# Reordering a four-engine WKV and FFN kernel: unit halves in every group, residuals over ScalarE and GpSimd, a last output in token halves

## The chip, the cores and the metric

The kernel runs on one core of a Trainium2 chip. The time is the device time of one launch in microseconds (us), as the median of several runs. One further execution was recorded by the hardware profiler, and every row below is from it.

## The reference

The inputs are 16 sequences of 128 tokens with 256 channels. A layer norm of x gives the keys k, a second tensor `ctx` gives the values v, and a WKV recurrence runs over the tokens of each channel. Its result is added to x. A second layer norm feeds a gated FFN with 704 inner channels and ternary weights, and its result is added too:

```
k = layernorm(x);  y = wkv(time_decay, time_first, k, ctx)
x1 = x + y
n = layernorm(x1)
g = (n @ gate_w.T) * gate_s;  u = (n @ up_w.T) * up_s
out = x1 + ((silu(g) * u) @ down_w.T) * down_s
```

All data is float32.

## The kernel before

The 16 sequences are worked in 8 units of 2 sequences (256 tokens, `UT`). Two units form a group of 512 tokens (`GT`), and there are 4 groups. Units 0 to 7 belong to groups 0 to 3 by twos.

**Front of a unit.** VectorE takes the statistics (`stats1`, `aggr1`), ScalarE makes the reciprocal deviation (`rstd1`, two small activations) and the exponentials `ek` (`expk`), and GpSimd makes the bias (`bias1`) and, for units 0 to 3, the products with v (`weigh`). TensorE transposes both to channels (`e_T`, `p_T`). VectorE runs two scans (`scan_e`, `scan_p`) and forms denominator and numerator (`denom`, `numer`). From unit 4 on VectorE multiplies by v after the transpose (`mulp`). ScalarE inverts the denominator by a logarithm and an exponential (`log_den`, `recip`), and GpSimd multiplies (`divide`) and adds to x (`add_y`), after `first` has added the first token's values.

**Second norm of a unit.** TensorE transposes back to tokens (`x1_T`), VectorE takes statistics (`stats2`, `aggr2`), GpSimd makes the reciprocal deviation with a power (`rstd2`; for units 0 and 1 ScalarE does that, `rstd2a`), ScalarE applies it (`norm2`), TensorE transposes to channels (`n_T`), ScalarE writes the high part (`high_n`) and VectorE the low part (`low_n`) of a pair in fp32r. All these transposes pass through one PSUM bank, `ps_x`.

**FFN of a group.** The 704 inner channels are 5 full tiles and a half tile; chunk number n is 6 * group + tile, so n runs from 0 to 23. `gate(n)` and `up(n)` are products of 4 matmuls each (two channel halves, high and low part) into a ring of 3 PSUM slots. A slot is freed when ScalarE has run `silu(n)` on a gate product, or VectorE `gated(n)` on an up product. ScalarE then writes the high part `hh` (`high_h`), GpSimd the low part `hl` (`low_h`), and `down(n)` adds 4 matmuls to `ps_d`. In the half tile gate and up share one slot; its parts are written by `high_h` and `low_rest`, and `down` has 2 matmuls. `finish(g)` on VectorE adds the residual, and SyncE stores it. `warm(k)` runs matmuls of no use to the result; `count` and `publish` pick between exact and raw weights.

Only in group 0 are the first three slots filled by unit halves (256 columns): `gatea` and `upa` for the first unit, `gate` and `up` for the second. ScalarE needs another table for the silu than for logarithm and exponential, so `tables` (L374) is a table load at each change.

The order of work on each engine is a list of calls written out by hand; each engine runs its list in order and waits on semaphores. These lines choose where work goes:

```
HALVED = 3
HIGH_POOL = ()
FIN_ACT = ()
RSTD_POOL = ()
```

SyncE issues all loads first (their order is the same in both kernels), then waits for each residual and issues its store.

Of the kernel before, what the change touches and what calls it, by code (L numbers as in the profile page):

```python
# [5 lines left out]
ALU = mybir.AluOpType  # L6
# [51 lines left out]
def build(nc, x_tok, x_ch, v_tok, v_ch, w_gu, w_d, vecs, out_ch):  # L58
    with ExitStack() as ctx:
# [166 lines left out]
        def _(sp):  # L226
# [23 lines left out]
            for g in range(GROUPS):  # L250
                for c in range(CC):
                    if g in FIN_ACT:
                        sp.wait_ge(s_res, FIN_ACT.index(g) + 1)
                    else:
                        sp.wait_ge(s_fin, CC * (g - len([i for i in FIN_ACT if i < g])) + c + 1)
                    sp.dma_start(out_ch[c * P:(c + 1) * P, g * GT:(g + 1) * GT],
                                 xc[:, c, g * GT:(g + 1) * GT]).then_inc(s_out, 16)
            sp.wait_ge(s_out, 16 * GROUPS * CC)

        @block.gpsimd  # L260
        def _(pool):
# [104 lines left out]
            rstd2(3); bias1(7); low_h(4); divide(4); add_y(4); rstd2(4); divide(5); add_y(5); low_h(6); low_h(7)
            rstd2(5); low_h(8); first(3); divide(6); add_y(6); low_h(9); low_h(10); rstd2(6); divide(7); add_y(7)
            low_h(12); low_h(13); rstd2(7); low_h(14); low_h(15); low_h(16); low_h(18); low_h(19); low_h(20)
            low_h(21); low_h(22)

        @block.scalar
        def _(act):
# [116 lines left out]
            rstd1(0); expk(0); elift_(); rstd1(1); expk(1); rstd1(3); log_den(0); expk(2); recip(0); wcheck(0)  # L489
            log_den(1); recip(1); wcheck(1); wcheck(2); log_den(2); recip(2); expk(3); rstd2a(0); rstd1(5); rstd2a(1)  # L490
            norm2(0); norm2(1); expk(4); high_n(0); log_den(3); high_n(1); expk(5); recip(3); tables(SILU); silu(0)
            silu(1); high_h(0); norm2(2); silu(2); high_h(1); silu(3); high_h(2); high_n(2); silu(4); high_h(3)
            silu(5); tables(LN_EXP); log_den(4); rstd1(7); high_h(4); recip(4); norm2(3); expk(6); high_n(3); expk(7)
            log_den(5); high_h(5); recip(5); tables(SILU); silu(6); silu(7); norm2(4); high_h(6); silu(8); high_n(4)
            high_h(7); silu(9); tables(LN_EXP); log_den(6); recip(6); high_h(8); norm2(5); tables(SILU); silu(10)
            high_n(5); high_h(9); silu(11); high_h(10); silu(12); high_h(11); tables(LN_EXP); log_den(7); recip(7)
            tables(SILU); silu(13); norm2(6); silu(14); high_n(6); high_h(12); silu(15); high_h(13); high_h(14)
            high_h(15); silu(16); norm2(7); silu(17); high_n(7); high_h(16); high_h(17); silu(18); silu(19)
            high_h(18); silu(20); high_h(19); silu(21); high_h(20); high_h(21); silu(22); silu(23); high_h(22)
            high_h(23)  # L500

        @block.vector
        def _(dve):
# [38 lines left out]
            def mulp(u):  # L542
# [44 lines left out]
            def numer(u):  # L587
# [64 lines left out]
            def finish_c(c):  # L652
# [3 lines left out]
                residual(GROUPS - 1, c)  # L656

            lift_(); stats1(0); aggr1(0); stats1(1); stats1(2); decay_(); aggr1(1); aggr1(2); stats1(3); scan_e(0)
            aggr1(3); denom(0); scan_p(0); scan_e(1); numer(0); denom(1); scan_p(1); scan_e(2); numer(1); denom(2)
            stats1(4); stats1(5); stats2(0); aggr1(4); aggr1(5); aggr2(0); stats2(1); publish(); aggr2(1); scan_e(3)  # L660
            scan_p(2); denom(3); numer(2); stats1(6); low_n(0); scan_p(3); low_n(1); numer(3); stats2(2); mulp(4)
# [187 lines left out]
```

## Time and profile before

| what | value |
|---|---|
| median of 3 runs | 104.97 us (104.68 to 105.11) |
| the profiled execution | 104.98 us |
| its span | 103.2 us |
| TensorE matmuls busy | 90.4 us (88%) |
| VectorE busy | 79.9 us (77%) |
| ScalarE busy | 78.2 us (76%) |
| GpSimd busy | 67.0 us (65%) |

The span is what the profiler recorded from the first to the last instruction; 1.8 us of the time lie outside it. In the rows PE is TensorE, PEld its weight loads, DVE VectorE, ACT ScalarE, POOL GpSimd, SPq the issue of DMAs by SyncE. L728 and the like are lines of the kernel before.

### The profile page before, as it was taken

The numbers are of one execution on the slowest core, as the hardware profiler recorded it, in microseconds if no ns is written. First come the engines' busy times: TensorE is split into PE (matmuls) and PEld (weight loads), VectorE is DVE, ScalarE is ACT, GpSimd is POOL, SyncE is SP. The second block draws the span as 40 slices with busy tenths as digits, with TensorE's granted clock in tenths as the row PEclk, the third lists the DMA queues.
The fourth block names the chain that finished last, engine by engine and source line by source line (L and its number), as shares of the span: only waits on it lengthen the run. The fifth ranks groups of instructions, "written<-read, shape, count | busy, mean of one in ns | idle before, by whom it ended". The sixth has DMA issues, their size and how long they took to land.

```text
span 103.2 us, 1646 instructions
## 1 busy us (share of the span) xinstructions
PE 90.4 (88%) x478; PEld 73.8 (71%) x478; DVE 79.9 (77%) x169; ACT 78.2 (76%) x136; POOL 67.0 (65%) x96
## 2 busy tenths in 40 slices
PE   3928989876699999996999999999999999999930
PEld 3917978854497778874788887887888878888610
DVE  1798499989998999899999998999962706543450
ACT  4273979999998779999999999999959634655300
POOL 2016627898999999896299779917899701764500
PEclk9997699999999999999999999999999999999995
DMA  1999999998000000000004000000500000410005
GB/s 39 338 345 389 389 368 375 365 381 318 17 0 0 0 0 3 0 0 6 0 0 181 22 0 0 6 3 0 193 10 0 0 0 0 177 36 0 0 27 189
DMA packets 6475, 10.78 MB, mean 104 GB/s; under 512 B 576, under 2 KB 3648, under 8 KB 6336
## 3 DMA queue, kind: packets, MB, share of 16 engines
q1 hardware_dynamic: 6320, 10.62, 28.5%
q8 instruction: 6, 0.10, 0.4%
q10 hardware_dynamic: 144, 0.03, 0.3%
q14 instruction: 5, 0.04, 0.1%
HBM read 8.55 MB, written 2.10 MB: 103 GB/s over the span
## 4 chain that ended last, share of the span: by engine, by line
PE 26%; POOL 23%; ACT 16%; issue 15%; DVE 7%; DMA 5%; SPq 2%; POOLq 2%; DVEq 1%; ACTq 0%
PE ps_f L728 16%; POOL hl L346 11%; DMA vt<-v_tok 5%; POOL xc L311 4%; PE ps_d L745 4%; ACT ek L405 4%; POOL yk L305 2%; ACT L374 2%; POOL vt L289 2%; ACT nt L434 2%; PE ps_f L756 2%; ACT rden L414 2%; ACT rden L419 2%; SPq L228 2%; ACT xh L445 2%
## 5 line engine op out<-in xcount | busy, mean ns | idle before, releaser
L728 PE MATMUL ps_f<-xh,wgu_r 128*128 128x512 f32 (+1 forms) x94 | 36.4, 392 | 0.7 <-DVE xl L616 0.4
L728 PE MATMUL ps_f<-xl,wgu_r 128*128 128x512 f32 (+1 forms) x94 | 35.1, 378 | 0.0
L346 POOL TENSOR_TENSOR hl<-h,hh 128x512 fp32r<-128x512 f32 x20 | 25.7, 1302 | 9.3 <-ACT hh L476 9.2
L631 DVE SCALAR_TENSOR_TENSOR h<-ps_f,vec,sil 128x512 f32<-128x512 f32 x20 | 14.9, 745 | 9.2 <-PE ps_f L728 6.1
L728 PEld LDWEIGHTS ps_f<-xh,wgu_r 128*128 128x128 f32 x94 | 17.7, 188 | 5.5 <-issue 1.4
L728 PEld LDWEIGHTS ps_f<-xl,wgu_r 128*128 128x128 f32 x94 | 17.7, 188 | 2.8
L465 ACT ACTIVATE sil<-ps_f,vec 128x512 f32<-128x512 f32 x20 | 13.7, 688 | 4.0 <-PE ps_f L728 3.7
L745 PE MATMUL ps_d<-hh,wd_r 128*128 128x512 f32 x40 | 16.3, 407 | 0.1
L476 ACT ACTIVATE hh<-h 128x512 fp32r<-128x512 f32 x20 | 12.5, 630 | 4.5 <-DVE h L631 4.5
L745 PE MATMUL ps_d<-hl,wd_r 128*128 128x512 f32 x40 | 15.7, 393 | 0.0
L756 PE MATMUL ps_f<-ident 128*128 128x128 f32 x84 | 13.4, 322 | 1.6 <-POOL ident L266 1.6
L756 PEld LDWEIGHTS ps_f<-ident 128*128 128x128 f32 x84 | 12.6, 235 | 1.6 <-POOL ident L266 1.6
L305 POOL TENSOR_TENSOR yk<-num,rden 128x508 f32<-128x508 f32 x8 | 10.2, 1281 | 3.6 <-DVE num L593 3.6
L374 ACT ACT_TABLE_LOAD x8 | 10.3, 1283 | 1.3 <-PEq L843 1.2
L558 DVE TENSOR_TENSOR_SCAN sbe<-decay,ps_a 128x512 f32<-128x512 f32 x8 | 9.7, 1212 | 1.8 <-PE ps_a L679 1.7
L311 POOL TENSOR_TENSOR xc<-xc,yk 128x508 f32<-128x508 f32 x8 | 10.3, 1283 | 0.6
L405 ACT ACTIVATE ek<-xt,nb,rs 128x256 f32<-128x256 f32 x16 | 8.7, 593 | 2.4 <-POOL nb L283 2.4
L569 DVE TENSOR_TENSOR_SCAN sbp<-decay,ps_b 128x512 f32<-128x512 f32 x8 | 9.6, 1205 | 0.0
L745 PEld LDWEIGHTS ps_d<-hh,wd_r 128*128 128x128 f32 x40 | 7.5, 188 | 2.2 <-POOL hl L346 0.7
L745 PEld LDWEIGHTS ps_d<-hl,wd_r 128*128 128x128 f32 x40 | 7.5, 188 | 1.3
L679 PE MATMUL ps_a<-ident,ek 128*128 128x128 f32 x32 | 5.2, 286 | 3.4 <-ACT ek L405 3.3
L434 ACT ACTIVATE nt<-ps_x,nb,rs 128x256 f32<-128x256 f32 x14 | 7.1, 558 | 0.9 <-POOL nb L327 0.8
(73 smaller groups left out, 135.0 us busy)
## 6 DMA issues: line engine op xcount, KB each, us to landing
xt<-x_tok SPq DMA_DIRECT2D x8, 256.0 KB, 6.9
xc<-x_ch SPq DMA_DIRECT2D x4, 512.0 KB, 9.8
out_ch<-xc SPq DMA_DIRECT2D x8, 256.0 KB, 2.5
wgu<-w_gu SPq DMA_DIRECT2D x1, 1408.0 KB, 9.4
vc<-v_ch SPq DMA_DIRECT2D x2, 512.0 KB, 9.1
wd<-w_d SPq DMA_DIRECT2D x1, 768.0 KB, 10.9
vt<-v_tok SPq DMA_DIRECT2D x2, 256.0 KB, 5.7
vt<-v_tok SPq DMA_DIRECT2D x1, 512.0 KB, 12.7
```

Of the source, the lines that this page charges most:

```text
L305: nc.gpsimd.tensor_tensor(yk[:, u % 2, :, 1:T], num[:, u % 2, :, 1:T], rden[:, u % 2, :, 1:T], ALU.mult).then_inc(s_y, 1)
L311: nc.gpsimd.tensor_tensor(later(xc, u), later(xc, u), yk[:, u % 2, :, 1:T].rearrange("p (c b) t -> p c b t", c=CC), ALU.add).then_inc(s_x1, 1)
L346: nc.gpsimd.tensor_tensor(hl[:, m, :], h[:, n % HS, :], hh[:, m, :].bitcast(F32), ALU.subtract).then_inc(s_hl, 1)
L374: nc.scalar.preload_act_table_set(name)
L405: last = nc.scalar.activation(ek[:, b, :], xt[:, b, :], ACT.Exp, scale=rs1[:, b:b + 1], bias=nb1[:, b:b + 1])
L465: nc.scalar.activation(sil[:, n % 2, :], f, ACT.Silu, scale=vec[:, V_GS + m:V_GS + m + 1]).then_inc(s_sil, 1)
L476: nc.scalar.activation(hh[:, m, :], h[:, n % HS, :], ACT.Copy).then_inc(s_hh, 1)
L558: nc.vector.tensor_tensor_scan(sbe[:, u % 2, :, :].rearrange("p q t -> p (q t)"), decay[:, :, :].rearrange("p q t -> p (q t)"), ps_a[:, :, ...
L631: nc.vector.scalar_tensor_tensor(h[:, n % HS, :] if m < FULL else up, up, vec[r, V_US + m:V_US + m + 1], sil[r, n % 2, :], ALU.mult, ALU.m ...
L728: last = nc.tensor.matmul(ps_f[:, i % RING, ts], w, a, start=c == 0 and x is xh, stop=c == CC - 1 and x is xl)
L745: last = nc.tensor.matmul(ps_d[:, c, :], wd_r[:, m, cs] if exact else wd[:, m, cs], a if exact else a.bitcast(F32), start=m == 0 and i == ...
L756: nc.tensor.matmul(ps_f[:, RING - 1, 0:P], ident[:, :], ident[:, :], start=True, stop=True)
```

## The change

Nothing of the computation changes. Eight edits go together:

- The first three slots of every group, not of group 0 alone, are filled by unit halves (`HALVED_GROUPS`).
- Chunks 7, 10 and 13 get their high part on GpSimd (`high_h` in GpSimd's list).
- The residuals of groups 0 and 1 are split: ScalarE scales `ps_d` into `dsc` (`settle`), GpSimd adds 512 x 2 columns (`add_res`).
- The first norm's reciprocal deviation of units 4 to 7 is made on GpSimd (`RSTD_POOL`).
- The last store of channel half 1 goes out in two token halves, with its residual in two halves (`finish_d`), and the last matmuls are in the order down(22), down(23), downb(22), downb(23).
- ScalarE takes `log_den(6)` and `log_den(7)` under one table, with 6 table loads in all where there were 8.
- Fewer `warm` matmuls in the front, and `e_T(4)` behind the first halves.
- All lists are in a new order. `JOINT` is empty, so `nd` is never called.

```
-HIGH_POOL = ()
-FIN_ACT = ()
-RSTD_POOL = ()
+HALVED_GROUPS = (0, 1, 2, 3)
+HIGH_POOL = (7, 10, 13)
+FIN_ACT = (0, 1)
+RSTD_POOL = (5, 7)
...
+        def halved(n, part):
+            g, m = divmod(n, MC)
+            return g in HALVED_GROUPS and 2 * m + part < HALVED
...
+            for i, (c, a, b) in enumerate(((0, 0, GT), (1, 0, UT), (1, UT, GT))):
+                sp.wait_ge(s_fin, done + i + 1)
+                store(c, slice(last + a, last + b))
...
GpSimd, new list
+            bias1(0); weigh(0); bias1(1); weigh(1); bias1(3); divide(0); whi(0); whi(1); first(0); add_y(0); divide(1)
+            add_y(1); weigh(2); whi(4); rstd2(0); rstd2(1); bias1(5); whi(2); weigh(3); first(1); divide(2); add_y(2)
+            whi(5); divide(3); whi(3); rstd2(2); low_h(0); add_y(3); first(2); low_h(1); bias1(7); low_h(2); low_h(3)
+            rstd2(3); low_h(4); first(3); divide(4); add_y(4); rstd2(4); divide(5); add_y(5); high_h(7); low_h(6)
+            low_h(7); low_h(8); low_h(9); rstd2(5); high_h(10); low_h(10); divide(6); add_y(6); rstd2(6); divide(7)
+            high_h(13); add_y(7); low_h(12); low_h(13); low_h(14); rstd2(7); low_h(15); low_h(16); add_res(0)
+            add_res(1); low_h(18); low_h(19); low_h(20); low_h(21); low_h(22)
ScalarE, new list
+            rstd1(0); expk(0); elift_(); rstd1(1); expk(1); rstd1(3); log_den(0); recip(0); expk(2); expk(3)
+            wcheck(0); log_den(1); recip(1); wcheck(1); wcheck(2); log_den(2); recip(2); rstd2a(0); rstd2a(1)
+            norm2(0); norm2(1); expk(4); high_n(0); high_n(1); log_den(3); expk(5); recip(3); tables(SILU); silu(0)
+            silu(1); high_h(0); high_h(1); silu(2); norm2(2); silu(3); high_h(2); high_n(2); silu(4); high_h(3)
+            silu(5); tables(LN_EXP); expk(6); log_den(4); high_h(4); recip(4); norm2(3); high_h(5); expk(7); high_n(3)
+            log_den(5); recip(5); tables(SILU); silu(6); silu(7); norm2(4); high_h(6); silu(8); settle(0); high_n(4)
+            silu(9); high_h(8); high_h(9); silu(10); silu(11); tables(LN_EXP); log_den(6); recip(6); norm2(5)
+            high_h(11); high_n(5); log_den(7); recip(7); tables(SILU); silu(12); silu(13); settle(1); norm2(6)
...
TensorE, new list up to group 1 and around the third table change
+                n_T(0); n_T(1); p_T(3); gatea(0); upa(0); gatea(1); gate(0); gate(1); x1_T(2); up(0); e_T(4); up(1)
+                gate(2); up(2); gate(3); up(3); n_T(2); gate(4); gate(5); down(0); x1_T(3); up(4); down(1); e_T(5)
+                down(2); gatea(6); down(3); upa(6); n_T(3); down(4); gatea(7); down(5); x1_T(4); gate(6); gate(7)
+                up(6); e_T(6); up(7); up(8); gate(8); gate(9); n_T(4); up(9); gate(10); down(6); x1_T(5); gate(11)
+                up(10); down(7); e_T(7); down(8); gatea(12); down(9); n_T(5); upa(12); down(10); gatea(13); down(11)
+                gate(12); x1_T(6); gate(13); up(12); up(13); up(14); gate(14); gate(15); n_T(6); up(15); gate(16)
...
+                gate(22); up(22); down(18); gate(23); down(19); down(20); downb(20); down(21); downb(21); down(22)
+                down(23); downb(22); downb(23)
...
+            warm(8); e_T(0); warm(3); p_T(0); warm(5); e_T(1); warm(6); p_T(1); warm(8); e_T(2); warm(4); x1_T(0)
+            warm(3); e_T(3); warm(3); x1_T(1); count(); p_T(2)
```

## Rows read from the trace of the kernel before

**Rows 1.** The page, part 2: 40 equal slices, tenths busy, and granted clock.
```profile
PE   3928989876699999996999999999999999999930
PEclk9997699999999999999999999999999999999995
```

**Rows 2.** Windows: stretch, length, busy by engine, granted clock, DMA share, GB/s.
```profile
5.36:9.00 3.64, 1.33 (x12) 1.14 (x11) 3.34 (x12) 1.70 (x6) 1.71 (x4) 0.99 1.00 350
9.00:12.20 3.20, 3.20 (x15) 3.20 (x16) 2.38 (x6) 2.64 (x7) 1.25 (x5) 0.50 0.99 406
...
21.40:24.98 3.58, 2.49 (x23) 1.94 (x23) 3.22 (x14) 3.38 (x12) 3.24 (x10) 1.00 1.05 381
24.98:28.48 3.50, 2.40 (x16) 1.69 (x16) 3.50 (x9) 3.50 (x8) 3.29 (x4) 1.00 0.16 57
...
32.22:46.50 14.28, 14.25 (x67) 10.92 (x68) 13.26 (x29) 12.49 (x23) 13.45 (x21) 1.00 0.00 1
46.50:48.75 2.25, 1.40 (x10) 0.83 (x9) 2.25 (x6) 2.23 (x5) 1.54 (x2) 1.00 0.02 7
48.75:71.00 22.25, 22.25 (x110) 18.14 (x109) 21.13 (x40) 21.61 (x31) 15.47 (x22) 1.00 0.07 25
71.00:97.32 26.32, 26.27 (x121) 20.88 (x120) 14.61 (x24) 16.71 (x29) 16.69 (x16) 1.00 0.11 41
```

**Rows 3.** Timeline, 23 to 33 us: start, length, engine, line, operation, idle before.
```profile
23.39 0.20 POOL L325 TENSOR_TENSOR mr<-mv,rs 128x2 f32<-128x2 f32 x1
...
23.90 1.02 ACT L434 ACTIVATE nt<-ps_x,nb,rs 128x256 f32<-128x256 f32 x2
...
31.39 1.27 ACT L465 ACTIVATE sil<-ps_f,vec 128x512 f32<-128x512 f32 x2
...
32.22 0.47 PE L728 MATMUL ps_f<-xh,wgu_r 128*128 128x512 f32 x1 [0.20 <-ACT sil L465]
```

**Rows 4.** Timelines of ScalarE and TensorE, 40 to 53 us.
```profile
40.05 0.68 ACT L467 ACTIVATE sil<-ps_f,vec 64x512 f32<-64x512 f32 x1
...
47.77 0.63 PE L679 MATMUL ps_a<-ident,ek 128*128 128x128 f32 x4 [0.85 <-ACT ek L405]
...
51.06 1.44 ACT L465 ACTIVATE sil<-ps_f,vec 128x512 f32<-128x512 f32 x2
...
52.07 0.39 PE L728 MATMUL ps_f<-xh,wgu_r 128*128 128x512 f32 x1
```

**Rows 5.** Groups by line and shape: count, busy us, mean ns, idle before.
```profile
L346 POOL TENSOR_TENSOR hl<-h,hh 128x512 fp32r<-128x512 f32 x20 | 25.7, 1302 | 9.3 <-ACT hh L476 9.2
...
L374 ACT ACT_TABLE_LOAD x8 | 10.3, 1283 | 1.3 <-PEq L843 1.2
...
L323 POOL TENSOR_TENSOR rs<-ve,mhalf 128x2 f32<-128x2 f32 x6 | 4.2, 705 | 0.5
...
L396 ACT ACTIVATE lv<-mv,epsc 128x4 f32<-128x4 f32 x3 | 0.8, 281 | 0.0
L334 POOL CAST wgu_r<-wgu 128x512 fp32r<-128x512 f32 x1 | 0.6, 613 | 0.0
```

**Rows 6.** Timeline: two neighbouring matmuls of unit halves.
```profile
28.83 0.28 PE L728 MATMUL ps_f<-xh,wgu_r 128*128 128x256 f32 x1
...
28.94 0.28 PE L728 MATMUL ps_f<-xl,wgu_r 128*128 128x256 f32 x1
```

**Rows 7.** Timeline, 97 to 103 us: the last chunk, residual and stores.
```profile
97.32 0.50 PE L745 MATMUL ps_d<-hh,wd_r 128*128 128x512 f32 x1
...
98.34 0.62 PE L745 MATMUL ps_d<-hx,wd_r 128*128 128x512 f32 x2
98.85 1.41 DVE L643 SCALAR_TENSOR_TENSOR xc<-ps_d,vec,xc 128x512 f32<-128x512 f32 x2 [1.46 <-PE ps_d L745]
99.62 0.99 SPq L256 DMA_DIRECT2D out_ch<-xc  x2
```

**Rows 8.** DMA issues: count, KB each, median us from issue to landing.
```profile
out_ch<-xc SPq DMA_DIRECT2D x8, 256.0 KB, 2.5
```

More of the change, by code:

```diff
@@ L213, in wait_finished, with wait_num @@
                 eng.wait_ge(s_fin, CC * (g + 1 - len([i for i in FIN_ACT if i < g])))
+        def wait_num(eng, u):
+            if u in JOINT:
+                eng.wait_ge(s_den, u + 1)
+            else:
+                eng.wait_ge(s_num, u + 1 - sum(i < u for i in JOINT))
         def wait_low(eng, n):
@@ L248, in _, with store @@
             load_x(6); load_x(7); load_v(4); load_res(2); load_res(3)
-            for g in range(GROUPS):
+            def store(c, ts):
+                sp.dma_start(out_ch[c * P:(c + 1) * P, ts], xc[:, c, ts]).then_inc(s_out, 16)
+            for g in range(GROUPS - 1):
                 for c in range(CC):
@@ L487, in settle @@
                     nc.scalar.activation(dsc[:, k % 2, c, :], ps_d[:, c, :], ACT.Copy, scale=vec[:, V_DS + c:V_DS + c + 1]).then_inc(s_set, 1)
[L489 to L497, printed above, removed]
@@ L502, in _ @@
+            silu(14); silu(15); high_h(12); high_n(6); silu(16); high_h(14); high_h(15); silu(17); high_h(16)
+            norm2(7); high_h(17); high_n(7); silu(18); silu(19); high_h(18); high_h(19); silu(20); silu(21)
+            high_h(20); silu(22); high_h(21); silu(23); high_h(22); high_h(23)
         @block.vector
@@ L655, in finish_c @@
                 dve.wait_ge(s_tail[c], 1)
[L656 to L661, printed above, removed]
@@ L667, in _, with finish_d @@
[L667 to L669 removed]
+                if c == 0:
+                    residual(GROUPS - 1, c)
+                else:
+                    residual(GROUPS - 1, c, slice(0, UT))
+            def finish_d(c):
+                residual(GROUPS - 1, c, slice(UT, GT))
@@ L715, in product @@
                 if half == 0:
-                    pe.wait_ge(s_xl, 1)
-                elif m == 0 and part == 0:
+                    pe.wait_ge(s_xl, GU * g + 1)
+                elif half == 1 or (m == 0 and part == 0):
                     pe.wait_ge(s_xl, GU * (g + 1))
@@ L782, in downb @@
                     down_(n, exact, (1,))
-                n_T(0); n_T(1); e_T(4); p_T(3); gatea(0); upa(0); gatea(1); x1_T(2); gate(0); gate(1); up(0); up(1)
-                gate(2); gate(3); up(2); up(3); n_T(2); gate(4); gate(5); x1_T(3); down(0); up(4); e_T(5); down(1)
-                down(2); down(3); n_T(3); down(4); e_T(6); x1_T(4); gate(6); up(6); gate(7); down(5); up(7); gate(8)
-                n_T(4); gate(9); up(8); x1_T(5); down(6); up(9); e_T(7); gate(10); gate(11); down(7); n_T(5); up(10)
@@ L794, in _ @@
+                up(16); x1_T(7); gate(17); down(12); gatea(18); down(13); upa(18); down(14); n_T(7); down(15)
+                gatea(19); down(16); gate(18); down(17); up(18); gate(19); up(19); gate(20); up(20); gate(21); up(21)
+                gate(22); up(22); down(18); gate(23); down(19); down(20); downb(20); down(21); downb(21); down(22)
+                down(23); downb(22); downb(23)
             pe.wait_ge(s_ident, 1)
-            warm(8); e_T(0); warm(3); p_T(0); warm(5); e_T(1); warm(8); p_T(1); e_T(2); warm(8); x1_T(0); warm(8)
```

84 lines of the change are left out of this document (42 added, 42 removed).

## The prediction

> **What bounds the kernel now.** I read the 40 slices first, to see which engine is never idle and where the clock is down. TensorE is at nine tenths from slice 11 on, but its clock was down once, early [rows 1]. Then I cut the span into windows at the places where TensorE's stream changes character. From 32.22 to 97.32 us it is busy all but some 1.0 us: 0.03 us idle up to 46.5, 0.85 us between 46.5 and 48.75, next to nothing after that [rows 2]. "Busy" hides the small joints, where a matmul starts late but its predecessor's drain still counts; added up from start to start they are another 1 us in that stretch. So what can change the time is four things: when the dense stream can start, the hole near 47 us, the half-rate clock, and the tail behind the last matmul. Whatever VectorE, ScalarE and GpSimd exchange elsewhere is covered.
>
> The dense stream does not start when the first product may run (28.48) but when slot 0 comes free, which needs `silu(0)`. ScalarE runs without a pause from `norm2(0)` at 23.90 to `silu(0)` at 31.39, 7.49 us, and TensorE's first product behind it starts at 32.22 [rows 3]. `norm2(0)` itself follows GpSimd's `rstd2(0)`, which started at 23.39 [rows 3] and stood behind other work there.
>
> **The change, part by part.** The sum is made against the profiled execution, 104.98 us (span 103.2 and 1.78 around it); the median of the runs is 104.97, so nothing has to be converted.
>
> *Start of the dense stream.* `norm2` twice, `expk(4)`, `high_n` twice, `log_den(3)`, `expk(5)`, `recip(3)` and a table load stand between 23.90 and 31.39 in both lists, so those 7.49 us stay. What moves is `norm2(0)`. In the new GpSimd list `divide(1)` need not wait for `numer(1)`, which VectorE now does earlier, and `weigh(2)` follows `add_y(1)` with only `weigh(2)` and one cast before `rstd2(0)`. I get it some 0.25 us earlier, and ScalarE's `rstd2a(1)` then ends at about the same moment. It could be 0 if that one is late, or 0.4. I take 0.25: silu(0) at 31.15. TensorE has the same six halves, `x1_T(2)` and `e_T(4)` to do before that as it had, so at full clock nothing is lost there. **-0.25.**
>
> *The hole near 47 us.* Between `silu(5)` (40.05) and `silu(6)` (51.06) ScalarE works for the units' fronts and norms without a pause; TensorE is idle 0.85 us for an `ek` in that stretch and reaches `up(7)` at 52.07 [rows 4]. The new list holds the same calls in that stretch less `rstd1(7)`, two small activations of 0.28 and about 0.2 us [rows 5]: 0.5 us less. `gate(4)` and `gate(5)` now run in one piece ahead of `down(0)`, which makes `silu(5)` about 0.55 us earlier. Against that, `rstd1(7)` went to GpSimd, where its power alone is 0.7 us [rows 5], ahead of `low_h(2)`, `low_h(3)` and `rstd2(3)`: `norm2(3)` on ScalarE waits for that last one, by my addition 0.35 us, and TensorE for `norm2(3)` 0.3 us and for `add_y(4)` 0.75 us. Net 0.5 + 0.55 - 0.35 = 0.7 for `silu(6)`; and `up(7)` follows it directly with the halves already in their slots, where before 0.3 us of `down(5)` and joints lay between. **-1.0** for `up(7)` (51.1). Ends: 0 (one more late GpSimd result, the size of one `low_h`, 1.3 us [rows 5], eats it) and 1.4 (the hole and its joints vanish whole).
>
> *Halves in groups 1 to 3.* A half product is 4 matmuls started 0.11 to 0.12 us apart [rows 6]; two halves make 0.93 us where the whole one takes 0.91, the rate of the stretch 48.75 to 71. Nine more products in halves: **+0.15**, between 0 and 0.3.
>
> *Work moved among engines.* GpSimd gains two `add_res`, each twice a 512-wide operation of 1.3 us, three casts of 0.61 us and two powers of 0.7 us [rows 5], some 9 us with the small ones. `add_res` stands behind `low_h(16)` and ahead of `low_h(18)`: queued behind it are the five last low parts, and `down(18)` wants the first of them at about 90 us; GpSimd reaches it at about 87. ScalarE gains four `settle` activations and loses three high parts, four small ones and two table loads of 1.28 us [rows 5]. VectorE loses four residuals. Between 71 and 97 ScalarE is busy 16.7 of 26.3 us and GpSimd the same [rows 2], which is the cover; if it were gone, each late low part costs its lateness. Stores of groups 0 and 1 are issued only at about 85, still far ahead of the last. **0**, up to +0.5.
>
> *Small joints after 71 us.* One of 0.2 us goes with the halves; the one at the last chunk, where `low_h(22)` is late, stays, since gate(23), silu(23) and high_h(22) follow one another as before. **-0.2.**
>
> *Tail.* Now: last matmuls from 98.34, residuals at 98.85 for 1.41, stores issued from 99.62 for 0.99 [rows 7]. With the new order channel half 0 is complete two matmuls earlier, its residual runs beside the rest, and the last piece is half a residual: 99.9 where it was 100.26. The issue gains the same 0.35. A store of 256 KB lands 2.5 us after its issue [rows 8]; half of one can land as late or up to 0.35 us sooner. **-0.4**, between 0.3 and 0.7. The third issue costs nothing, as it waits for its data.
>
> At full clock: 104.98 - 0.25 - 1.0 + 0.15 - 0.2 - 0.4 = **103.3**.
>
> *The clock.* The new TensorE list is thin where it was dense enough. By my addition `p_T(2)` ends near 23.0, `n_T(0)` and `n_T(1)` are four transposes each, and `p_T(3)`, behind `weigh(3)` on GpSimd, comes at 27.65; `e_T(4)`, which filled part of that, stands later. That is 1.3 us of work in 4.65. Before, the same stretch had 2.49 us in 3.58 and 2.40 in 3.50 and kept its clock, while 1.33 us in 3.64 (5.36 to 9.00) was followed by 3.2 us at half rate, the 1.2 of the two levels [rows 2]. The new thin stretch is nearer to the one that lost it, so I expect a fall at 26 or 27 us. The price: in 3.2 to 3.5 us at half rate, partly ahead of the dense stream, TensorE does half its work. If full rate is back at 29.4, `up(1)` starts 0.7 us late; at 31.1, 1.45; at 32.9, 2.3. The waits of 0.3 and 0.75 us before `up(7)` then absorb part, as ScalarE's and GpSimd's work did not slow down. Left are 0.3, 1.0 and 1.9. I take 0.9: **104.2**; I state 104.1, as parts of the stretch may be better filled than in my addition.
>
> The Trainium skill ("TensorE: Matmul & The Clock Gate", Part 1) puts it so: "the default state is throttled, and activity releases the throttle". By that rule the thinner stretch speaks against this change, 104.1 where rows of the engines alone would give 103.3; the trace agrees with it at 9.00 to 12.20, where the granted clock was 0.50 [rows 2].
>
> **The rivals.**
> - *The clock holds* (0.3). For it: each stretch of 3.5 us in the later front kept it so far. Then 103.3, within 103.0 and 103.7.
> - *ScalarE's long stretch without a silu starves the ring* (0.12). One table stretch now holds log_den(6), recip(6), norm2(5), high_h(11), high_n(5), log_den(7), recip(7) between two loads, some 7.5 us from silu(11) to silu(12), and TensorE lives on three halves and downs 7 to 11. In my addition `up(13)` finds its slot free 0.15 us early. If anything feeding it (a low part of 1.3 us, `den(7)`) is late by one operation, TensorE waits 1.2: 104.5 with the clock held, about 105 with the fall.
> - *Slower: half rate lasts into the dense stream* (0.13). Full rate comes back only after dense work, at 33.8: TensorE has then done half of 6.15 us, 3.1 us late, of which 0.8 is absorbed. 103.3 + 2.3 = 105.6. It decides for slower from a return later than about 33.7; earlier ones end below 105.5.
> - *The change only reshuffles* (within the first case): the hole near 47 gives nothing and the tail 0.3, with the fall: 105.
>
> **How the numbers follow.** Likeliest (0.45): faster middle and tail, a clock fall partly absorbed, 104.1, its own range 103.5 to 105.0. Within 0.5% (0.52 us, about what a measurement of this kernel tells from no change) lies 104.45 to 105.5. Faster: 0.3 from the held clock, 0.32 of the likeliest, a little of the third: 0.64. Slower: the slower rival and a rest: 0.14. Same: 0.22. The range 103.1 to 105.2 leaves out the slower rival and little else.
>
> **What would show it.** `silu(0)` near 31.2 and `up(1)` behind it; granted clock under 1 between 26 and 33; `up(7)` near 51 (held) or 52; TensorE with no wait over 0.3 us from there; the last matmuls 1.3 us (held) or 0.4 us (fall) earlier than 98.3; from their end to the end of the span 0.4 us less. The forecast is wrong if the front before 23 us shifts (another transpose or load late), or if GpSimd, now some 9 us fuller, becomes what TensorE waits for.

## The result and the profile after

The changed kernel took 106.56 us in the median of ten executions (105.49 to 109.19), beside 105.14 us for the kernel before. The ratio is 1.0147 with a 95% interval of 1.0081 to 1.0212: **slower, by about 1.5 us** (0.9 to 2.2). Forecast were 104.1 us and a range that ended at 105.2. Executions more than 1.5% above the fastest of their kernel are left out of all ratios, so that a ratio can differ from the quotient of the medians beside it.

The profiled execution of the changed kernel took 106.12 us, with a span of 104.3. I follow the delay against the kernel before, from one place to the next:

| start of | before | after | difference |
|---|---|---|---|
| `silu(0)` | 31.39 | 32.19 | +0.80 |
| `up(1)`, the first product behind it | 32.22 | 33.73 | +1.51 |
| `up(7)` | 52.07 | 53.27 | +1.20 |
| last chunk | 97.32 | 98.86 | +1.54 |
| end of the span | 103.2 | 104.3 | +1.1 |

So all of the loss is there at 34 us. The slices of the page (part 2), to be read against [rows 1], show why: the clock is down in two places now, and the second reaches into slice 12, where the dense stream of products begins.

```profile
PE   3929998846499999999799999999999999999950
PEclk9995799998558999999999999999999999999998
```

The same in windows, as in [rows 2]: stretch, length, busy by engine with counts, granted clock, DMA share, GB/s.

```profile
5.10:8.50 3.40, 1.25 (x11) 1.25 (x10) 2.97 (x13) 1.90 (x7) 1.24 (x3) 0.94 1.07 374
8.50:11.50 3.00, 2.91 (x14) 2.62 (x14) 2.96 (x7) 2.02 (x5) 1.64 (x4) 0.50 0.96 402
22.40:25.40 3.00, 0.98 (x6) 0.74 (x7) 3.00 (x7) 2.42 (x7) 2.37 (x9) 0.96 0.96 350
25.40:28.40 3.00, 1.51 (x8) 1.12 (x7) 2.18 (x5) 2.85 (x6) 2.94 (x5) 0.50 0.09 33
28.40:32.00 3.60, 3.60 (x19) 3.60 (x18) 2.68 (x6) 2.69 (x4) 3.05 (x4) 0.50 0.00 0
32.00:34.00 2.00, 2.00 (x18) 2.00 (x18) 0.91 (x3) 1.27 (x2) 1.40 (x2) 1.00 0.00 0
...
47.02:53.27 6.25, 5.37 (x37) 4.17 (x35) 5.64 (x12) 6.11 (x10) 3.81 (x6) 1.00 0.00 0
53.27:71.00 17.73, 17.73 (x99) 14.90 (x99) 16.25 (x29) 15.62 (x25) 14.62 (x18) 1.00 0.01 1
71.00:98.86 27.86, 27.80 (x140) 22.98 (x139) 14.74 (x26) 17.74 (x30) 23.15 (x23) 1.00 0.16 57
```

TensorE was busy 0.98 of the 3.00 us to 25.40, then the granted clock was 0.50 (the 1.2 GHz level) for 6.6 us. In the last 3.6 us of these it was busy without a pause and still did 19 matmuls where a stretch at 2.4 GHz holds nearly twice as many (33 in the first experiment below). From 53.27 on it is busy all but 0.06 us: nothing is lost there, and GpSimd, now busy 23.15 of 27.86 us, does not hold it up.

The timeline of 22 to 34 us, as in [rows 3], shows where the gaps come from (start, length, engine, line, operation; in brackets the idle time before it and what ended it).

```profile
22.58 0.20 POOL L346 TENSOR_TENSOR mr<-mv,rs 128x2 f32<-128x2 f32 x1
23.09 1.02 ACT L455 ACTIVATE nt<-ps_x,nb,rs 128x256 f32<-128x256 f32 x2 [0.17 <-POOL nb L348]
23.86 1.03 POOL L298 TENSOR_TENSOR rs<-lv,mhalf 128x4 f32<-128x4 f32 x1
24.17 0.66 PE L745 MATMUL ps_x<-ident,nt 128*128 128x128 f32 x4 [1.77 <-ACT nt L455]
25.55 1.09 ACT L426 ACTIVATE ek<-xt,nb,rs 128x256 f32<-128x256 f32 x2 [0.52 <-POOL nb L304]
27.64 1.12 PE L727 MATMUL ps_ab<-ident,vt 128*128 128x128 f32 x4 [1.49 <-POOL vt L310]
...
32.19 1.27 ACT L486 ACTIVATE sil<-ps_f,vec 128x512 f32<-128x512 f32 x2 [1.08 <-PE ps_f L767]
...
33.73 0.48 PE L767 MATMUL ps_f<-xh,wgu_r 128*128 128x512 f32 x1
```

TensorE waits 1.77 us ahead of `n_T(0)` and 1.49 ahead of `p_T(3)`. In the kernel before the wait ahead of `n_T(0)` was 0.83 us, behind `warm(2)` and `p_T(2)`, and ahead of `p_T(3)` stood `e_T(4)`, with 0.32 us of waiting:

```profile
24.98 0.66 PE L706 MATMUL ps_x<-ident,nt 128*128 128x128 f32 x4 [0.83 <-ACT nt L434]
...
26.96 0.66 PE L679 MATMUL ps_a<-ident,ek 128*128 128x128 f32 x4 [0.32 <-ACT ek L405]
```

In the changed kernel the halves run at half rate, and ScalarE, which had its table for `silu(0)` loaded, waits 1.08 us for them. Two neighbouring matmuls of 256 columns start 0.21 us apart there, where they started 0.11 apart in [rows 6]. There is also a wait in ScalarE's row at 25.55: `bias1(5)` on GpSimd, with its power over 4 columns (1.03 us), is 0.52 us late for `expk(4)`.

Around 47 to 53 us, as in [rows 4]:

```profile
46.45 1.02 ACT L455 ACTIVATE nt<-ps_x,nb,rs 128x256 f32<-128x256 f32 x2 [0.39 <-POOL nb L348]
47.52 0.66 PE L745 MATMUL ps_x<-ident,nt 128*128 128x128 f32 x4 [0.22 <-ACT nt L455]
50.70 0.63 PE L737 MATMUL ps_x<-ident,xc 128*128 128x128 f32 x4 [0.57 <-DVE xl L648]
...
52.53 1.27 ACT L486 ACTIVATE sil<-ps_f,vec 128x512 f32<-128x512 f32 x2
...
53.27 0.50 PE L767 MATMUL ps_f<-xh,wgu_r 128*128 128x512 f32 x1
```

The wait of 0.85 us for an `ek` is gone. In its place stand 0.22 us for `norm2(3)`, 0.57 us for `low_n(3)`, which must empty `ps_x` before `x1_T(4)` may fill it, and a pause of 0.34 ahead of `up(7)`. Of these only the last lies on the path: `up(7)` starts when `silu(6)` (52.53) has emptied a slot, and ScalarE shows no wait for TensorE between `silu(5)` at 41.23 and `silu(6)`.

The tail, as in [rows 7] and [rows 8]:

```profile
98.86 0.50 PE L784 MATMUL ps_d<-hh,wd_r 128*128 128x512 f32 x1
99.93 1.57 DVE L675 SCALAR_TENSOR_TENSOR xc<-ps_d,vec,xc 128x512 f32<-128x512 f32 x3 [0.99 <-PE ps_d L784]
100.11 0.40 PE L784 MATMUL ps_d<-hx,wd_r 128*128 128x512 f32 x1
100.71 1.31 SPq L265 DMA_DIRECT2D out_ch<-xc  x3
```
```profile
out_ch<-xc SPq DMA_DIRECT2D x2, 128.0 KB, 2.4
out_ch<-xc SPq DMA_DIRECT2D x7, 256.0 KB, 2.6
```

The residual of channel half 0 now starts 0.18 us ahead of the last matmul. From the start of the last chunk to the end of the span it is 104.3 - 98.86 = 5.44 us, where before it was 103.2 - 97.32 = 5.88.

### The profile page after: what moved, and what is told of

It reads as the page before. It is cut to its first block, busy times and chain, and to the rows that moved or that the text cites. A ratio compares the mean times of both kernels' runs of the same rounds, so it can differ in the third digit from the quotient of the medians.

```text
span 104.3 us, 1729 instructions
## 1 busy us (share of the span) xinstructions
PE 91.1 (87%) x510; PEld 77.3 (74%) x510; DVE 77.7 (74%) x166; ACT 75.9 (73%) x131; POOL 75.8 (73%) x105
## 4 chain that ended last, share of the span: by engine, by line
PE 38%; POOL 25%; issue 12%; ACT 8%; DMA 5%; DVE 4%; SPq 2%; POOLq 1%; DVEq 0%; ACTq 0%
PE ps_f L767 21%; POOL hl L367 10%; PE ps_d L784 8%; DMA vt<-v_tok 5%; POOL xc L382 5%; PE ps_f L795 3%; PE ps_ab L727 3%; POOL vt L310 2%; POOL rs L298 2%; ACT rden L435 2%; SPq L242 2%; PE ps_x L737 2%; ACT junk L477 2%; POOL rs L344 1%; PE ps_x L745 1%
## 5 line engine op out<-in xcount | busy, mean ns | idle before, releaser
L767 PE MATMUL ps_f<-xh,wgu_r 128*128 128x512 f32 (+1 forms) x112 | 39.8, 366 | 0.1
L767 PE MATMUL ps_f<-xl,wgu_r 128*128 128x512 f32 (+1 forms) x112 | 38.5, 353 | 0.0
L767 PEld LDWEIGHTS ps_f<-xh,wgu_r 128*128 128x128 f32 x112 | 22.3, 199 | 3.7 <-issue 0.7
L767 PEld LDWEIGHTS ps_f<-xl,wgu_r 128*128 128x128 f32 x112 | 22.2, 199 | 2.6
L795 PE MATMUL ps_f<-ident 128*128 128x128 f32 x80 | 12.9, 321 | 1.6 <-POOL ident L287 1.6
L795 PEld LDWEIGHTS ps_f<-ident 128*128 128x128 f32 x80 | 12.1, 235 | 1.6 <-POOL ident L287 1.6
L497 ACT ACTIVATE hh<-h 128x512 fp32r<-128x512 f32 x17 | 10.6, 628 | 2.8 <-DVE h L663 2.7
L326 POOL TENSOR_TENSOR yk<-frac,rden 128x508 f32<-128x508 f32 x8 | 10.2, 1280 | 1.0 <-DVE frac L613 0.5
L589 DVE TENSOR_TENSOR_SCAN sums<-decay,ps_ab 128x512 f32<-128x512 f32 x8 | 9.7, 1211 | 1.0 <-PE ps_ab L727 1.0
L578 DVE TENSOR_TENSOR_SCAN sums<-decay,ps_ab 128x512 f32<-128x512 f32 x8 | 9.7, 1208 | 0.2
L718 PE MATMUL ps_ab<-ident,ek 128*128 128x128 f32 x32 | 4.9, 276 | 3.0 <-ACT ek L426 2.1
```

The lines of the kernel that those rows point to most:

```text
L326: nc.gpsimd.tensor_tensor(yk[:, u % 2, :, 1:T], num[:, u % 2, :, 1:T], rden[:, u % 2, :, 1:T], ALU.mult).then_inc(s_y, 1)
L497: nc.scalar.activation(hh[:, m, :], h[:, n % HS, :], ACT.Copy).then_inc(s_hh, 1)
L578: nc.vector.tensor_tensor_scan(sbe[:, u % 2, :, :].rearrange("p q t -> p (q t)"), decay[:, :, :].rearrange("p q t -> p (q t)"), ps_a[:, :, ...
L589: nc.vector.tensor_tensor_scan(sbp[:, u % 2, :, :].rearrange("p q t -> p (q t)"), decay[:, :, :].rearrange("p q t -> p (q t)"), ps_b[:, :, ...
L767: last = nc.tensor.matmul(ps_f[:, i % RING, ts], w, a, start=c == 0 and x is xh, stop=c == CC - 1 and x is xl)
L795: nc.tensor.matmul(ps_f[:, RING - 1, 0:P], ident[:, :], ident[:, :], start=True, stop=True)
```

## The experiments

My theory after the result: the clock fall costs all of the loss. Rivals: the order of the other engines costs something by itself; moving `e_T(4)` is enough; the tail or the halves are at fault. Each kernel below was timed beside the kernel before on the same chip. Different groups of them ran on different chips, so ratios are compared there, not medians. Every one of them computes the whole reference; `warm` adds matmuls whose result nobody reads.

**Filling the thin stretch.**

```
-                n_T(0); n_T(1); p_T(3); gatea(0); ...
+                warm(5); n_T(0); warm(1); n_T(1); warm(5); p_T(3); gatea(0); ...
```

> The changed kernel with idle matmuls put into its thin front stretch: warm(5) ahead of n_T(0), warm(1) between n_T(0) and n_T(1), warm(5) ahead of p_T(3). Nothing else moves. Theory 1 (the half-rate clock is what makes the change slower): the granted clock stays at 1 from 13 us on, up(1) starts near 32.0 instead of 33.7, and the time falls by 1.5 to 2.5 us, to 103.5 to 104.5, below the kernel before. Rival (the new order itself is slow, and the waits before up(7) absorb what the clock costs): the clock holds too, but up(7) stays near 53 and the time falls by less than 0.5 us.

Measured: 104.71 us beside 104.99, ratio 0.9967 (0.9928 to 1.0006). The three windows of this kernel that answer to those from 22.40 on:

```profile
22.40:25.40 3.00, 2.16 (x20) 2.13 (x20) 3.00 (x8) 2.47 (x7) 2.36 (x9) 1.00 0.98 359
25.40:28.40 3.00, 2.23 (x21) 2.04 (x20) 2.20 (x5) 2.82 (x6) 2.94 (x5) 1.00 0.08 29
28.40:32.00 3.60, 3.60 (x33) 3.43 (x31) 3.51 (x9) 3.57 (x6) 3.52 (x4) 1.00 0.00 0
```

Eleven matmuls of no use took the ratio from 1.0147 to 0.9967, a factor of 1.0181 or 1.9 us, give or take 0.8 by the two intervals. ScalarE's waits for GpSimd are as long as they were (0.16 and 0.52 us); its wait of 1.08 us for the halves is gone. The fall was there in every execution of the changed kernel, not in the profiled one alone: their mean clocks lie between 0.936 and 0.967, those of the filled one between 0.983 and 1.0. In the two profiled executions the difference is 33.73 - 31.99 = 1.74 us at `up(1)`, 1.72 at `up(7)` (51.55) and 1.7 at the end (102.6). Of the 1.74 us nothing was absorbed later. So the fall is the cause of the loss, which is shown. Also shown: without it the change gains at most 0.7% (0.8 us), not the 1.7 us of the prediction.

**The transposes of `e_T(4)` as filler.**

```
-                n_T(0); n_T(1); p_T(3); ...; x1_T(2); up(0); e_T(4); up(1)
+                n_T(0); n_T(1); e_T(4); p_T(3); ...; x1_T(2); up(0); up(1)
```

> The changed kernel with e_T(4) back where it was before, between n_T(1) and p_T(3). Theory 1a (the fall comes from thinning, and e_T(4) fills enough of the hole): clock held, time as with the idle matmuls, 103.5 to 104.5. Rival 1b (four transposes are too little; the gap of 1.8 us ahead of n_T(0) and the fewer idle matmuls do it): clock still falls near 25.5, and the time is that of the changed kernel or 0.4 us less, because TensorE no longer does e_T(4) behind up(0).

107.28 us, ratio 1.0216 (1.0158 to 1.0275). The clock still falls at about 25.4: `e_T(4)` waits for `expk(4)` and runs at 26.62, behind the fall. A filler that itself waits until after the fall does not prevent it.

**One gap filled.** Only the `warm(5)` ahead of `n_T(0)`; then only those behind it.

```
+                warm(5); n_T(0); n_T(1); p_T(3); ...           (first gap)
+                n_T(0); warm(1); n_T(1); warm(5); p_T(3); ...  (second gap)
```

> The changed kernel with warm(5) ahead of n_T(0) only; the gap of 1.5 us ahead of p_T(3) stays. Theory A (it is the gap ahead of n_T(0), 22.4 to 24.2 us, that drops the clock at 25.4; what comes later is dense enough): clock held in most runs, time within 0.3 us of the kernel with all eleven, 104.5 to 105.0. Rival B (the gap ahead of p_T(3) does as much harm): the clock falls later, near 28, and the time is 105.5 to 107.

> The changed kernel with warm(1) ahead of n_T(1) and warm(5) ahead of p_T(3), and none ahead of n_T(0): the complement of the run with warm(5) ahead of n_T(0) only. Theory (either gap is enough to lose the clock in some executions, and this one leaves the earlier gap): clock falls at 25 to 26 us, but more work behind the fall brings full rate back sooner, near 29 us in some executions; 105 to 106.5. Rival (the second gap alone mattered): clock held, 104.1 to 104.8.

First gap: 105.86 us, ratio 0.9981 (0.9922 to 1.0041), mean clock of an execution between 0.965 and 0.998. That ratio flatters it, as it rests on the four shortest of twelve executions; the median of all twelve is 0.9 us above the 104.97 of the kernel before, and one of the twelve, at 104.03 us, has a clock of 0.998, the others 0.965 to 0.992. Second gap: 105.23 us, ratio 1.0014 (0.9977 to 1.0052), 0.967 to 0.992. Windows of the first, then of the second:

```profile
22.40:25.40 3.00, 2.25 (x18) 2.00 (x18) 3.00 (x6) 2.31 (x6) 2.36 (x9) 1.00 1.04 379
25.40:28.40 3.00, 1.12 (x9) 0.90 (x8) 2.20 (x6) 2.98 (x6) 3.00 (x4) 0.94 0.10 36
28.40:32.00 3.60, 3.60 (x21) 3.60 (x21) 2.50 (x5) 2.95 (x5) 3.51 (x4) 0.58 0.00 0
```
```profile
22.00:25.00 3.00, 1.24 (x10) 0.92 (x7) 3.00 (x10) 2.73 (x9) 2.46 (x8) 0.94 1.04 379
25.00:28.00 3.00, 3.00 (x16) 2.98 (x15) 2.18 (x6) 2.51 (x5) 2.85 (x6) 0.50 0.14 51
28.00:31.00 3.00, 3.00 (x28) 3.00 (x27) 2.62 (x6) 2.98 (x5) 2.92 (x3) 1.00 0.00 0
```

With the first gap filled, the fall comes later and is mostly out of the way of the transposes, but the halves run at half rate: `silu(0)` at 31.61 waits 0.64 us for them. With the second filled, the fall comes at the old place, but TensorE is then busy without a pause, the full rate is back at 28, ahead of the halves, and `silu(0)` starts at 31.06 with no wait. So each thin stretch is enough for a fall of its own. In these two profiles the price of a fall hangs on what runs under it; the two ratios do not tell the kernels apart.

**The early fall.** The kernel before has a fall at 9 us as well [rows 2], and so has the changed one. Four more warm matmuls at the start fill the stretch ahead of it.

```
-            warm(8); e_T(0); warm(3); p_T(0); ...
+            warm(12); e_T(0); warm(3); p_T(0); ...
```

> The changed kernel with warm(12) for warm(8) at the very start and nothing in the later thin stretch. Theory (each thin stretch loses the clock for itself; the early fall at 8.5 us has nothing to do with the one at 25.4): the early fall is gone, the later one stays, time 105.5 to 107. Rival (the later fall is a consequence of the early one, which shifts the front): the clock holds throughout, time near 104.1.

106.16 us, ratio 1.0095 (1.0060 to 1.0130). In the page's slices of this kernel the early fall is gone and the later one has stayed. It is longer than it was in this execution, whose mean clock (0.951) is the lowest of twelve; the others have 0.960 to 0.967:

```profile
PEclk9999999995556999999999999999999999999999
```

The later fall is thus no consequence of the early one. By the two ratios (1.0147 and 1.0095) the early one costs some 0.5%, but their intervals overlap.

**Thinning the kernel before.** The same cause in the other kernel, with nothing else changed: eight warm matmuls less, those between `x1_T(0)` and `x1_T(1)`.

```
-            ...; e_T(2); warm(8); x1_T(0); warm(8)
+            ...; e_T(2); warm(8); x1_T(0)
```

> The kernel before with one block of idle matmuls, warm(8) between x1_T(0) and x1_T(1), taken out; nothing else. TensorE then has some 0.7 us of work between 19.1 and 22.1 us. Theory 1 (a thin stretch in this part of the front costs the clock in any order): the granted clock falls between 20 and 25 us and is back only after several us of dense products, time 1 to 2.5 us above the kernel before. Rival (the fall in the changed kernel comes from something else in its order): clock stays at 1 there, time within 0.3 us of the kernel before.

106.01 us, ratio 1.0095 (1.0055 to 1.0135). The windows of its profiled execution, a long one of 107.19 us:

```profile
19.10:22.10 3.00, 0.34 (x4) 0.10 (x1) 3.00 (x10) 2.88 (x6) 2.06 (x2) 1.00 1.08 368
22.10:25.60 3.50, 2.98 (x18) 2.62 (x19) 2.48 (x14) 2.69 (x10) 3.25 (x8) 0.51 0.98 356
25.60:29.00 3.40, 2.97 (x15) 2.22 (x14) 2.92 (x5) 3.37 (x8) 2.49 (x5) 0.50 0.02 8
```

The thinned stretch is followed by half rate in this order too, although here it ended at 29.0. Of the other eight executions one has its mean clock of 0.929 too, and seven have 0.967 to 0.984, so these spent less time at half rate; the ratio, which leaves this one out, still shows the loss. One set of filler less costs the old order 1%.

**The tail alone**, put on the kernel before: store and residual in token halves, and the last matmuls in the new order.

```
-            low_rest(23); finish_c(0); finish_c(1)
+            low_rest(23); finish_c(0); finish_c(1); finish_d(1)
...
-                downb(22); down(23); downb(23)
+                down(23); downb(22); downb(23)
```

> The kernel before with the tail of the change alone: down(23) ahead of downb(22), the residual of the last channel half in two token halves, three stores at the end. Theory (0.4 us of the tail is real and independent of the rest): from the last matmul's start to the end of the span 4.2 us instead of 4.6, time 0.4 us below the kernel before. Rival (the end is set by the landing of the last store, and two stores land no sooner than one): within 0.1 us of the kernel before.

104.48 us, ratio 0.9951 (0.9916 to 0.9985). In its profile the last chunk starts at 95.73 and the span ends at 101.2: 5.47 us, where the kernel before has 5.88. The tail gives its 0.4 us in either kernel.

**The order with the clock held.** Both kernels have the tail here, and both have `warm(12)` at the start; the changed one also has the eleven fillers of the first experiment.

```
-            warm(8); e_T(0); ...
+            warm(12); e_T(0); ...
...
-                n_T(0); n_T(1); p_T(3); ...                      (new order only)
+                warm(5); n_T(0); warm(1); n_T(1); warm(5); p_T(3); ...
```

> The kernel before with the tail of the change and warm(12) in place of warm(8) at the very start, to fill the gap ahead of e_T(0) after which the clock was at half from 9 to 12.2 us. Theory (that early fall costs the front about 1 us, since e_T(1) and p_T(1) stand behind slow idle matmuls): clock near 1 throughout, silu(0) 0.5 to 1.2 us earlier, time 103.2 to 104.0. Rival (the front is set by the loads and GpSimd, and idle matmuls only delay e_T(0)): time within 0.3 us of the tail alone, 104.5, or above.

> The changed kernel with the eleven idle matmuls of the thin stretch and warm(12) at the very start. Theory: both falls are gone; since its profiled run with the eleven alone already had the clock at 1 throughout at 104.4, this gives 104.2 to 104.7 at every run, less spread. Rival: the early fall still matters where it occurred, and the median falls by 0.5 us or more against 104.7.

Old order: **103.71 us** (103.52 to 103.97), ratio 0.9893 (0.9866 to 0.9920). New order: 104.10 us (103.91 to 104.33), ratio 0.9929 (0.9903 to 0.9955). Both ran at a granted clock of 0.99 to 1.0, on one chip. One of the old order's six executions (103.97) is longer than the shortest of the new order (103.91), and all others are shorter, so the new order by itself loses about 0.4 us. From place to place, new less old: `norm2(0)` -0.31 (22.78 against 23.09), `silu(0)` +0.32 (30.79 against 30.47), from there to `up(7)` -0.30, from there to the last chunk +0.29, the tail equal. It gains where it was meant to at 47 us, but only 0.3, and gives that back. ScalarE's `silu(5)` and `silu(6)`, first in the old order, then in the new one with its `norm2(3)` between them:

```profile
39.21 0.68 ACT L474 ACTIVATE sil<-ps_f,vec 64x512 f32<-64x512 f32 x1
...
50.16 1.45 ACT L472 ACTIVATE sil<-ps_f,vec 128x512 f32<-128x512 f32 x2
```
```profile
39.10 0.68 ACT L488 ACTIVATE sil<-ps_f,vec 64x512 f32<-64x512 f32 x1
...
44.37 1.02 ACT L455 ACTIVATE nt<-ps_x,nb,rs 128x256 f32<-128x256 f32 x2 [0.43 <-POOL nb L348]
...
50.45 1.27 ACT L486 ACTIVATE sil<-ps_f,vec 128x512 f32<-128x512 f32 x2
```

From one to the other it is 10.95 us in the old order and 11.35 in the new one.

**One power back on ScalarE**, in the new order with the clock held: the first norm's deviation of units 4 and 5.

```
-RSTD_POOL = (5, 7)
+RSTD_POOL = (7,)
...
-            ... rstd2a(0); rstd2a(1)
+            ... rstd2a(0); rstd2a(1); rstd1(5)
```

> The changed kernel with the clock held (eleven idle matmuls and warm(12)) and unit 5's first-norm deviation back on ScalarE, rstd1(5) behind rstd2a(1). Theory (GpSimd's power over four columns, 1.03 us, makes expk(4) wait 0.5 us, and this is why silu(0) is not earlier than in the kernel before although norm2(0) is): norm2(0) 0.3 us later, no wait ahead of expk(4), silu(0) 0.1 to 0.3 us earlier, time 0.1 to 0.3 us below 104.1. Rival (expk(4)'s wait is covered by what comes later): no change or 0.3 us slower.

103.79 us (103.59 to 104.28), ratio 0.9893 (0.9862 to 0.9924), where its parent had 104.10 and 0.9929 (0.9903 to 0.9955). ScalarE's `expk(4)` in the parent, then `silu(0)`:

```profile
25.22 1.09 ACT L426 ACTIVATE ek<-xt,nb,rs 128x256 f32<-128x256 f32 x2 [0.52 <-POOL nb L304]
...
30.79 0.69 ACT L486 ACTIVATE sil<-ps_f,vec 128x512 f32<-128x512 f32 x1
```

The same in this kernel:

```profile
24.80 1.09 ACT L426 ACTIVATE ek<-xt,nb,rs 128x256 f32<-128x256 f32 x2
...
30.37 1.26 ACT L486 ACTIVATE sil<-ps_f,vec 128x512 f32<-128x512 f32 x2
```

The wait is gone, and `silu(0)` and the end of the span both come 0.4 us earlier (101.8 where it was 102.2). The two intervals overlap, so it is the rows that show the gain. With it the new order stands at the ratio of the old one, 0.9893, and its profiled span of 101.8 us is beside 101.9 there: as far as these runs resolve it, this one power is what the new order lost by itself.

**Each other part undone, in the new order.** The halves of groups 1 to 3 taken back, first in the changed kernel, then with the clock held. With the clock held also the residuals of groups 0 and 1 back on VectorE, and the three high parts back on ScalarE.

```
-HALVED_GROUPS = (0, 1, 2, 3)          (halves)
+HALVED_GROUPS = (0,)
-  down(2); gatea(6); down(3); upa(6); n_T(3); down(4); gatea(7); down(5); x1_T(4)
+  down(2); down(3); n_T(3); down(4); down(5); x1_T(4)
...
-FIN_ACT = (0, 1)                      (residuals)
+FIN_ACT = ()
-  gated(8); scan_p(6); ...
+  gated(8); finish(0); scan_p(6); ...
-  gated(13); gated(14); ...
+  finish(1); gated(13); gated(14); ...
...
-HIGH_POOL = (7, 10, 13)               (high parts)
+HIGH_POOL = ()
-  silu(9); high_h(8); high_h(9); silu(10); silu(11); tables(LN_EXP); ...
+  high_h(7); silu(9); high_h(8); high_h(9); silu(10); silu(11); high_h(10); tables(LN_EXP); ...
-  silu(14); silu(15); high_h(12); high_n(6); ...
+  silu(14); high_h(12); silu(15); high_h(13); high_n(6); ...
```

> The changed kernel with unit halves in group 0 only: gatea and upa of groups 1 to 3 are taken out of TensorE's list and their products run whole where the second halves stood. Theory (the halves of groups 1 to 3 cover the waits for low_n and x1_T(4) and cost 0.15 to 0.4 us in spacing): without them TensorE waits up to 1.4 us more ahead of up(7), and the time rises by 1 to 1.5 us over the changed kernel. Rival (the halves buy nothing, since the engines' chains set up(7) anyway, and only cost): time 0.2 to 0.4 us below the changed kernel.

> The changed kernel with the clock held and unit halves in group 0 only. Theory (the halves of groups 1 to 3 cover waits of some 2.4 us in this order, at either clock, as in the earlier comparison): time 2 to 3 us above 104.1. Rival (the earlier loss came with the clock's fall): within 1 us of 104.1.

> The changed kernel with the clock held and the residuals of groups 0 and 1 back on VectorE (finish(0) behind gated(8), finish(1) behind numer(7)), without settle and add_res. Theory (the move is worth nothing either way, as TensorE waits for neither): within 0.2 us of 104.1. Rival (VectorE would be late with gated or numer without the move): TensorE waits 0.3 us or more between 55 and 75 us, time 0.3 to 1.0 us above 104.1.

> The changed kernel with the clock held and the high parts of chunks 7, 10 and 13 back on ScalarE. Theory (covered, worth nothing): within 0.2 us of 104.1, unless high_h(10) ahead of the table stretch delays silu(12) past the 0.15 us that up(13) has to spare, which would cost up to 0.5. Rival (GpSimd is the fuller engine, and giving it less is a gain): 0.2 us or more below 104.1.

Halves undone: 108.93 us, ratio 1.0346 (1.0292 to 1.0400), and with the clock held 106.85 us, 1.0192 (1.0158 to 1.0226), by the ratios 2.8 us more than the parent (0.9929). Residuals undone: 106.17 us, 1.0112 (1.0083 to 1.0141), 1.9 us more. High parts undone: 105.78 us, 1.0097 (1.0058 to 1.0135), 1.8 us more. Of the residuals and the high parts I had expected that they are worth nothing, and both expectations missed. TensorE's longest waits, one fence for each (clock held): halves, residuals, high parts. In the parent the first two of them were 0.26 and 0.57 us, the others absent; the first kernel has two more, of 0.35 and 0.53 us, at 64.92 and 82.37.

```profile
45.21 0.66 PE L745 MATMUL ps_x<-ident,nt 128*128 128x128 f32 x4 [1.20 <-ACT nt L455]
48.39 0.63 PE L737 MATMUL ps_x<-ident,xc 128*128 128x128 f32 x4 [1.03 <-DVE xl L648]
```
```profile
59.48 0.63 PE L737 MATMUL ps_x<-ident,xc 128*128 128x128 f32 x4 [0.53 <-DVE xl L648]
...
74.22 0.50 PE L767 MATMUL ps_f<-xh,wgu_r 128*128 128x512 f32 x1 [0.77 <-DVE h L663]
```
```profile
65.66 0.55 PE L745 MATMUL ps_x<-ident,nt 128*128 128x128 f32 x3 [1.60 <-ACT nt L455]
```

Each part is needed by the order that it stands in, and what the prediction called covered is covered only there: with a residual back, VectorE's `low_n` and `gated` are late for TensorE, with the high parts back ScalarE's `norm2` is. That they cost so much to undo says nothing of what they gain over the old order, which has none of them and is 0.4 us faster. Places for the residuals and high parts other than mine were not tried.

## Why the prediction was wrong

It had the fall of the clock as the cause of a loss. It was wrong in an overlap that did not happen, the absorption of that loss, and in the sizes of four terms, nearly all in one direction.

**The clock, the step that failed most.** The prediction said "I take 0.9". Measured is 1.9 us (filling the gaps, by ratios), 1.7 in the profiles. The fall came at 25.4, where 26 or 27 was said, after a thin stretch as it was described: 0.98 us of work in 3.00. Where the prediction had "3.2 to 3.5 us at half rate", the trace has 6.6. Of the price, about half of the miss is the return at 32.0 us: between the three returns that were costed, midway between the last two. The other half is the sentence "The waits of 0.3 and 0.75 us before `up(7)` then absorb part". They absorbed nothing, since ScalarE was not ahead: against the kernel with the gaps filled, `silu(0)` waited for the halves and came 1.03 us later, `silu(5)`, whose products were late by then, 1.77 (41.23 against 39.46), and `silu(6)` 1.72 (52.53 against 50.81). Lateness of 1.74 us at `up(1)` was 1.72 at `up(7)`. The Trainium skill ("TensorE: Matmul & The Clock Gate", Part 1) has the throttled rate as the default, which activity releases. The windows agree as to the fall, which followed 0.98 us of work in 3.00 and did not follow 2.16; the release came here only behind 3.60 us of unbroken work.

**The start of the dense stream.** "Those 7.49 us stay" failed: with the clock held they are 8.01 (22.78 to 30.79). `norm2(0)` itself came 0.81 us earlier in the profile after, and 0.31 at held clock, near the 0.25 forecast. But `bias1(5)` on GpSimd now stands between it and `expk(4)`. The row that I had priced a power by was one of 2 columns, 705 ns [rows 5]; this one has 4 and takes 1.03 us. It made `expk(4)` wait 0.52 us, and putting it back brought `silu(0)` 0.42 us forward. At held clock the start was 0.32 us later than in the old order, not 0.25 earlier.

**The hole near 47 us.** "-1.0" failed: the gain at held clock is 0.30. Two of its three terms were right. From `silu(0)` to `silu(5)` the new order is 0.43 us shorter, forecast 0.55, and from `silu(6)` to `up(7)` 0.27, forecast 0.3. The third, ScalarE's way from `silu(5)` to `silu(6)`, was forecast 0.5 - 0.35 = 0.15 us shorter and is 0.40 longer (11.35 against 10.95). `rstd1(7)` went, 0.42 us; the wait of `norm2(3)` for GpSimd, 0.43, near the 0.35 forecast, took that back. The remaining 0.4 us is the spacing of the same calls in the new order: from `norm2(3)` to the next call it is 1.04 us where it was 0.90, and so in small amounts at the others. Why, no run tells. TensorE waited 0.57 us for `low_n(3)`, which I had not counted, but `up(7)` did not hang on it; the 0.75 us forecast for `add_y(4)` was not seen. The sum also took 0.25 and 1.0 us off, while the `up(7)` named beside it, 51.1, has only the 1.0.

**Halves and joints.** +0.15 and -0.2 were forecast, -0.05 in sum; measured is +0.29 from `up(7)` to the last chunk. Added up from start to start in TensorE's timelines at held clock, the six halved products in that stretch cost 0.17 us more than whole ones (48 matmuls at 0.121 us, where 24 take 0.2345), the whole products 0.10 more than in the old order, and transposes and downs the same within 0.03. So the halves were priced a little low, and of the joint of 0.2 us that was to go nothing is seen.

**Work moved among engines.** The 0 held as the changed kernel is made: TensorE is idle 0.06 us in all from 53.27 to the last chunk, and behind the two `add_res` (4.79 us) GpSimd itself waits 0.20 us for ScalarE's high part before it starts `low_h(18)` at 89.14. In the front it failed, as above: `bias1(5)` with its power is work moved too. **The tail** gave 0.44, forecast 0.4.

The miss adds up so: at full clock the sum was 103.3, and with the gaps filled the changed kernel took 104.71, 1.4 us more. The fall cost 1.9 us where 0.9 was taken, 1.0 us more. Together 2.4 us, from 104.2 to 106.6. At held clock the misses of the start (0.57), the hole (0.70) and the halves and joints (0.34) make 1.6 us.

**The rivals.** That the clock holds (0.3) did not happen. The closest was the slower one, "half rate lasts into the dense stream", with 105.6 and 0.13. The rate came back at 32.0, not at its 33.8, and the kernel was slower all the same. The point from which it decides, given as 33.7, was too late, since it counted on 0.8 us being absorbed and on a full-clock sum of 103.3. "The change only reshuffles" had the full-clock part best, since `up(7)` starts at 51.17 in the old order and at 51.19 in the new one at held clock, but it too put the fall too cheap, at 105. The rival of ScalarE's long stretch did not happen: TensorE shows no wait for a slot of the ring between 53 and 71 us.

What stays open: the executions of the changed kernel differ more than their clocks say (106.08 us at 0.947, 107.02 at 0.950). Why the rate came back at 32.0 in this one after 3.6 us of unbroken work, and at 28 in the kernel with the second gap filled, no run explains.

## What to carry to other kernels

Before taking out matmuls of no use, or moving work in a part where TensorE waits for others, add up its busy time in windows of the new list and ask what runs under the half rate that may follow: if a result there is what the next engine waits for, take the whole delay as the price, with nothing absorbed later. Compare two orders with the clock held in both: here that left 0.4 us between them, and the gains that were real, the tail and the fillers, could be had in either (ratio 0.9893 in the old order, and 0.9893 in the new one with the power put back).

## What the runs showed that I had not expected

- Ahead of the fall at 25.4 TensorE had worked 0.98 us in 3.00; its longest gap there was 1.77 us.
- The half rate then lasted 6.6 us, though TensorE was busy 1.51 of the first 3.00 and all of the last 3.60. In the thinned kernel before it lasted from 22.1 to 29.0, with TensorE busy 5.95 of 6.90 us.
- A power on GpSimd over 128x4 takes 1.03 us, over 128x2 0.705 us, with 128x2 products at 0.20: two columns more cost 0.32 us.
- A store of 128 KB lands 2.4 us after its issue and one of 256 KB 2.6: halving it gains little by itself. The gain of the tail comes from what starts earlier.
- Four warm matmuls more at the start, with the clock then held from the first transposes on, are part of the best kernel: 103.71 us beside 104.48 with the tail alone.
